# Choosing each token's two experts in two parts: twelve tiles during the attention, four behind it

## The chip, the cores and the metric

One Trainium2 chip, one core of it. A core has TensorE (PE, matrix products, with its weight loads shown as PEld), VectorE (DVE), ScalarE (ACT), GpSimd (POOL) and the queue that issues transfers (SP). The engines run their own instruction streams in order and meet at semaphores. The metric is the device time of one execution in microseconds (us); lower is better.

## The reference, cut to what matters

```python
x = x + attention(_ln_c(x))                    # 8 images of 16 x 16 tokens, 256 features
t = x.reshape(8, 256, 256)
xt = _ln_t(t).reshape(-1, 256)                 # 2048 tokens
scores = jnp.einsum('td,ed->te', xt, gate_w)   # 8 experts
probs = jax.nn.softmax(scores, axis=-1)
expert_weights, expert_indices = jax.lax.top_k(probs, 2)
expert_weights = expert_weights / expert_weights.sum(-1, keepdims=True)
x1 = jax.nn.silu(jnp.einsum('ti,eoi->teo', xt, w1))
x3 = jnp.einsum('ti,eoi->teo', xt, w3)
expert_outs = jnp.einsum('teo,eio->tei', x1 * x3, w2)
sel = jnp.take_along_axis(expert_outs, expert_indices[:, :, None], axis=1)
out = t + jnp.einsum('tai,ta->ti', sel, expert_weights).reshape(t.shape)
```

The attention runs along rows and along columns of each image. The hidden width of an expert is 1024. Everything is float32; the kernel splits each operand of a large product into a high and a low part and adds three products.

## The kernel before, in words

A tile is 128 tokens; there are 16 tiles, two for each image, and a tile's logits are 8 columns of a 128-partition tensor `logits`.

The first stage is a hand-written pipeline over the images. `phase1` calls an engine's `step(i, par, lags)` for i = 0 to 10, and the flags in `lags` say which parts of three successive images are worked on: `NOW` and `LAST` are projection and scores of images i and i-1, `OLD` is the output of image i-2 (DVE adds it into `x_sb` at L843 and takes its moments at L731 and L734), `OLDEST` normalizes image i-3 (POOL computes `rstd`, then `xn2` is written), transposes it, and multiplies it with the gate: PE's `gate`, ACT's `gate_copy` at L621, which writes two tiles of `logits` and counts `gate_ready`. The last two steps are i = 9 (`OLD | OLDEST`) and i = 10 (`OLDEST`). All engines go through the same steps; on each, the order of the code is the order of execution.

Into the last steps the preparation of the first expert's weights is woven, in 12 units: PE transposes (`first_t`), ACT rounds to the high part (`first_hi`, L673), DVE subtracts to get the low part (`first_lo`, L384). `first_t` of unit u writes bank u % 4 and so waits until the low part of unit u-4 is done.

The second stage routes. DVE chooses the two experts of all 16 tiles at once (L897 to L904): largest logit, a tie broken by rank, a one-hot `one`, the largest pushed down in `others`, the second likewise; then `both` (their sum, in another order of its axes) and `behind` (difference of the two logits). A running count over tiles (`incl`, L907) is multiplied on PE with matrices of ones (three rank products), DVE makes out of that each token's slot, then one-hot matrices by quarters (L947 to L951), PE multiplies them to a table of rows (8 products for each quarter), POOL gathers the first tile with an indirect transfer, and PE makes the table of gate weights (L962 is its input). Between these PE runs products without use (`keep_hot`: 32 ahead of the table, 4 between its quarters, 14 and 8 behind). ACT computes `exp2` out of `behind` once its own units 8 to 11 are done, and DVE's `gw_sum` (L915) waits for it.

The third stage runs over the experts and, for each, over its tiles of gathered tokens; PE is its bound.

`ch.link` issues an instruction and makes DVE wait for its end; `ch.mark` only counts it, `ch.wait` waits for all counted. Tensors named with `sb1` belong to the first stage, those named with `sbr` to the second, and the second's lie over the first's, in the order in which they are written down; `wq_sb`, `wk_sb`, `wv_sb`, `wo_sb`, `woT` come first among the first stage's and are read only while the attention's combined weights are made.

Of the kernel before, what the change touches and what calls it, by code (L numbers as in the profile page):

```python
# [21 lines left out]
P = 128  # L22
B, H, W, D = 8, 16, 16, 256
E, I = 8, 1024
K = 2
IMG = H * W
TOK = B * IMG
TT = TOK // P
# [9 lines left out]
TCOLS = TILES_MAX + 2  # L38
# [7 lines left out]
QUART = P // BLK  # L46
SPAN = 64
TABLE_STEP = TT // 4
WARM_UP = 12
WARM_NORM = 6  # L50
WARM_FILL = 16
# [4 lines left out]
NEG = -1e30  # L56
PARTS = 3
PAIR = 2
PAIRS = K * TT // PAIR


ALU = mybir.AluOpType
ACT = mybir.ActivationFunctionType
AX = mybir.AxisListType.X
F32 = mybir.dt.float32
F32R = mybir.dt.float32r
BF16 = mybir.dt.bfloat16
F16 = mybir.dt.float16
# [31 lines left out]
def build(nc, x, Wq, bq, Wk, bk, Wv, bv, Wo, bo, sigma, gate_w, w1, w2, w3, out):  # L100
# [4 lines left out]
    with ctx:  # L105
# [22 lines left out]
        logits = sb("logits", [P, TT, E])  # L128
# [17 lines left out]
        rank_w = sb("rank_w", [P, E])  # L146
# [72 lines left out]
        def sbr(name, shape, dt=F32):  # L219
            return sb(name, shape, dt, rt)  # L220

        lanes1h = sbr("lanes1h", [P, PAIRS, P, PAIR], BF16)
        tile_is = sbr("tile_is", [P, PAIRS, TCOLS, PAIR], F16)
        rows1h = sbr("rows1h", [P, PAIRS, TCOLS, PAIR], F16)
        gates1h = sbr("gates1h", [P, PAIRS, PARTS, TCOLS, PAIR], BF16)
        gw_1 = sbr("gw_1", [P, K * TT])
        gw_2 = sbr("gw_2", [P, K * TT])
        others = sbr("others", [P, TT, E])
        eq = sbr("eq", [P, TT, E])
        rm = sbr("rm", [P, TT])  # L230
        one = sbr("one", [P, K, TT, E])
        both = sbr("both", [P, E, TT], BF16)
        incl = sbr("incl", [P, E, TT], BF16)
        top = sbr("top", [P, K, TT])
        behind = sbr("behind", [P, TT])
        exp2 = sbr("exp2", [P, TT])
        gw_sum = sbr("gw_sum", [P, TT])
        gw = sbr("gw", [P, K, TT])
# [39 lines left out]
        gate_ready, gw_ready, entry_ready, gates1h_ready, gates_mm, rows_ready = map(sem, (  # L278
            "gate_ready", "gw_ready", "entry_ready", "gates1h_ready", "gates_mm", "rows_ready"))
# [445 lines left out]
        def _(dve):  # L725
            ch = Chain(dve, chain_dve, apart)
# [25 lines left out]
            for m in range(M2):  # L752
                last = nc.vector.tensor_scalar(xn[0][:, m, :], x_sb[:, m, :], mv1[:, m, 0:1], rstd1[:, m:m + 1], ALU.subtract, ALU.mult)
# [3 lines left out]
            for c in range(KC):  # L757
                nc.vector.tensor_copy(bq_bc[:, c, :], bq_col[:, c:c + 1].broadcast_to([P, P]))
                last = nc.vector.tensor_copy(bv_bc[:, c, :], bv_col[:, c:c + 1].broadcast_to([P, P]))
# [28 lines left out]
            for c in range(KC):  # L788
                last = nc.vector.tensor_tensor(vo_lo[:, c, 0:D + 1], bank[4 + c][:, 0:D + 1], vo_hi[:, c, 0:D + 1].bitcast(F32),
                                               ALU.subtract)  # L790
# [7 lines left out]
            def step(i, par, lags):  # L798
# [4 lines left out]
                if lags == OLDEST:  # L803
                    dve.wait_ge(last_rstd, 1)
                    dve.wait_ge(xn2_stored[1 - par], (i + par - 2) * 8)
                    for m in range(M2):
                        last = nc.vector.tensor_scalar(xn2[1 - par][:, m, :], x_sb[:, (i - 3) * M2 + m, :], mv2[1 - par][:, m, 0:1],
                                                       rstd2[:, m:m + 1], ALU.subtract, ALU.mult)
                    last.then_inc(xn2_ready, 1)
                    first_lo(4, 8)  # L810
                if lags == OLD | OLDEST:
                    first_lo(2, 3)
                if lags & NOW and lags & LAST:
                    norm_lo(i, par)
                if lags & LAST:
# [4 lines left out]
                    for m in range(M2):  # L820
# [3 lines left out]
                        ins = nc.vector.tensor_tensor_reduce(out=s_row[:, m, :], in0=S[:, m * IMG + m * P:m * IMG + (m + 1) * P],  # L824
                                                             in1=row_bias[:], scale=1.0, scalar=-3e38, op0=ALU.add, op1=ALU.max,
                                                             accum_out=s_max[:, m, 0:1])
# [3 lines left out]
                    for m in range(M2):  # L830
                        ins = nc.vector.tensor_scalar(TOP[m], s_max[:, m, :], cq[:, m, :], -1.0, ALU.add, ALU.mult)  # L831
                    ch.link(ins)
                    for m in range(M2):
                        ins = nc.vector.tensor_scalar(s_neg[:, m, :], TOP[m], cq[:, m, :], None, ALU.add)
# [3 lines left out]
                if lags & OLD:  # L838
                    dve.wait_ge(o_mm, i - 1)
                    dve.wait_ge(xb_ready, i - 1)  # L840
                    for m in range(M2):
                        view = x_sb[:, bass.ds((i - 2) * M2 + m, 1), :].rearrange("p t d -> p (t d)")
                        last = nc.vector.scalar_tensor_tensor(view, O[:, m * D:(m + 1) * D], p_inv[:, m, 1:2], view, ALU.mult, ALU.add)  # L843
# [4 lines left out]
                    moments(range(M2), lambda m: x_sb[:, bass.ds((i - 2) * M2 + m, 1), :].rearrange("p t d -> p (t d)"),  # L848
                            st2, mv2[par], ln2_stats)
                if lags == OLD | OLDEST:  # L850
                    first_lo(3, 4)
                if lags & LAST:
                    dve.wait_ge(p_exp, i)
                    if not lags == NOW | LAST:
# [2 lines left out]
                    for m in range(M2):  # L857
                        ins = nc.vector.tensor_scalar(p_ratio[:, m, :], p_inv[:, m, 0:1], p_sum[:, m, 1:2], None, ALU.mult)  # L858
                    ch.link(ins)
                    for m in range(M2):  # L860
                        own = p_col[:, m, m * P:(m + 1) * P]
                        ins = nc.vector.scalar_tensor_tensor(own, p_row[:, m, :], p_ratio[:, m, :], own, ALU.mult, ALU.add)  # L862
# [3 lines left out]
                if lags & NOW:  # L866
                    dve.wait_ge(q_hi, i + 1)
                    for c in range(KC):
                        ins = nc.vector.scalar_tensor_tensor(qT_lo[:, c, :], Q[:, c * IMG:(c + 1) * IMG], qbias[:, c:c + 1],  # L869
                                                             qT_hi[:, c, :].bitcast(F32), ALU.add, ALU.subtract)  # L870
                    ins.then_inc(q_lo, 1)
                    dve.wait_ge(v_hi_ready, i + 1)
                    for m in range(M2):
                        nc.vector.tensor_scalar(cq[:, m, :], V[m][:, D:D + 1], bqk[:], None, ALU.add)
                        ins = nc.vector.tensor_tensor(v_lo[par][:, m, :], V[m][:, 0:VC], v_hi[par][:, m, :].bitcast(F32), ALU.subtract)  # L875
                    ins.then_inc(v_lo_ready, 1)

            def first_lo(a, b):

                for u in range(a, b):  # L880
                    prep_lo_unit(dve, nc.vector, u, u, 0, FT)
# [1 line left out]
            phase1(dve, step)  # L883


            def over_experts(ap):
                return ap.unsqueeze(2).broadcast_to([P, TT, E])

            dve.wait_ge(gate_ready, B)
            dve.wait_ge(scattered, 16)  # L890
            dve.wait_ge(consts, 2 + 9)


            for k in range(K):
                src = (logits, others)[k]
                if k == 1:
                    ch.link(nc.vector.scalar_tensor_tensor(others[:], one[:, 0], NEG, logits[:], ALU.mult, ALU.add))  # L897
                ch.link(nc.vector.reduce_max(top[:, k, :], src[:], axis=AX))
                ch.link(nc.vector.tensor_tensor(eq[:], src[:], over_experts(top[:, k, :]), ALU.is_ge))
                ch.link(nc.vector.tensor_tensor(eq[:], eq[:], rank_w[:].unsqueeze(1).broadcast_to([P, TT, E]), ALU.mult))  # L900
                ch.link(nc.vector.reduce_max(rm[:], eq[:], axis=AX))
                ch.link(nc.vector.tensor_tensor(one[:, k], eq[:], over_experts(rm[:]), ALU.is_equal))
            ch.mark(nc.vector.tensor_tensor(both[:].rearrange("p e t -> p t e"), one[:, 0], one[:, 1], ALU.add))
            nc.vector.tensor_tensor(behind[:], top[:, 1, :], top[:, 0, :], ALU.subtract).then_inc(second_ready, 1)  # L904
            ch.wait()

            nc.vector.tensor_tensor_scan(incl[:].rearrange("p e t -> p (e t)"), carry[:].rearrange("p e t -> p (e t)"),  # L907
# [36 lines left out]

            for h in range(0, PAIRS, TABLE_STEP):
                r = slice(h, h + TABLE_STEP)
# [12 lines left out]
            for h in range(0, PAIRS, PAIRS // 2):  # L959
                r = slice(h, h + PAIRS // 2)  # L960
                for part in range(PARTS):
                    last = nc.vector.tensor_tensor(gates1h[:, r, part], tile_is[:, r], by_pair(entry[:, part, :], r, TCOLS), ALU.mult)  # L962
# [373 lines left out]
```

## Time and profile before

| | |
|---|---|
| median of 3 runs | 492.4 us (492.17 to 492.42) |
| the profiled execution | 491.6 us |
| its span, first to last instruction | 489.8 us |
| busy: PE, PEld, DVE, ACT, POOL | 454.9, 400.3, 294.4, 209.0, 275.8 us |
| mean granted TensorE clock | 0.963 |
| last logits written by ACT | 103.75 us of the span |
| first product of the third stage | 125.57 us of the span |

The time is that of the whole program; the span leaves out 1.8 us around it. In the rows, a start and a duration stand in us from the span's start; a group's mean is in ns. "[1.59 <-ACT logits L621]" says how long the engine was idle before the instruction, and what ended the wait. PEclk 0.50 is TensorE at 1.2 GHz, 1.00 at 2.4 GHz.

### The profile page before, as it was taken

How to read it: one execution, taken by the hardware profiler on the slowest of the kernel's cores; microseconds unless marked ns; L12 is line 12 of the kernel's file. 1: busy time of each engine (PE TensorE's matmuls, PEld its weight loads, DVE VectorE, ACT ScalarE, POOL GpSimd, SP SyncE). 2: the span in 40 equal slices, each digit the busy share in tenths (PEclk: the TensorE clock that was granted, in tenths of full speed). 3: DMA queues.
4: the chain of work that ended last, by engine and by line, in shares of the span. 5: the costliest groups of instructions: out<-in, count | busy, mean ns of one | idle time of the engine just before them, and what ended most of it. 6: DMA issues, size and time to landing. Idle time of an engine off the chain costs nothing.

```text
span 489.8 us, 10074 instructions
## 1 busy us (share of the span) xinstructions
PE 454.9 (93%) x2895; PEld 400.3 (82%) x2896; DVE 294.4 (60%) x820; ACT 209.0 (43%) x560; POOL 275.8 (56%) x321
## 2 busy tenths in 40 slices
PE   5997999878899999999999999999999999999990
PEld 4997999766788888888878888888888888888870
DVE  4599999679765565566446645664764466444430
ACT  1244655550355455355345534553553355323320
POOL 8186775202467478478527852885687268623221
PEclk9699999859999999999999999999999999999996
DMA  7801121296087179367516841684575111111211
GB/s 235 313 1 47 65 80 51 75 177 121 23 146 149 33 119 166 60 109 132 105 21 107 137 99 21 107 148 88 97 117 118 32 20 28 32 29 24 31 21 11
DMA packets 81288, 42.77 MB, mean 87 GB/s; under 512 B 60808, under 2 KB 79120, under 8 KB 81008
## 3 DMA queue, kind: packets, MB, share of 16 engines
q1 hardware_dynamic: 73728, 32.64, 31.0%
q0 software_dynamic: 7088, 9.84, 11.9%
q8 instruction: 10, 0.16, 0.1%
q14 instruction: 14, 0.11, 0.1%
q10 hardware_dynamic: 448, 0.01, 0.1%
HBM read 33.30 MB, written 9.18 MB: 87 GB/s over the span
## 4 chain that ended last, share of the span: by engine, by line
PE 75%; DVE 16%; issue 3%; DMA 2%; ACT 1%; POOL 1%; SPq 0%; DVEq 0%; POOLq 0%
PE bank L1047 66%; PE bank L1044 10%; DMA wo_sb<-in_L_conv_Wo_dram 2%; DVE st L731 2%; DVE x_sb L843 1%; DVE s_col L821 1%; DVE qT_lo L869 1%; DVE p_col L862 1%; DVE v_lo L875 1%; DVE pT_lo L801 1%; DVE gates1h L962 1%; DVE bank L831 1%; DVE p_ratio L858 1%; DVE xnT_lo L769 1%; DVE lanes1h L947 1%
## 5 line engine op out<-in xcount | busy, mean ns | idle before, releaser
L1047 PE MATMUL bank<-w_hi,xgT_hi 128*128 128x512 f32 x288 | 122.8, 426 | 4.1 <-issue 4.0
L1047 PE MATMUL bank<-w_lo,xgT_hi 128*128 128x512 f32 x288 | 114.0, 396 | 0.0
L1047 PE MATMUL bank<-w_hi,xgT_lo 128*128 128x512 f32 x288 | 113.4, 394 | 0.0
L979 DVE TENSOR_TENSOR hid<-bank,gated 128x256 f32<-128x256 f32 x144 | 60.1, 418 | 79.8 <-ACT gated L691 79.7
L691 ACT ACTIVATE gated<-bank 128x256 f32<-128x256 f32 x144 | 55.4, 385 | 114.1 <-PE bank L1047 113.9
L983 DVE TENSOR_TENSOR hT_lo<-bank,hT_hi 128x256 fp32r<-128x256 f32 x144 | 59.8, 415 | 66.9 <-ACT hT_hi L695 66.9
L569 POOL DMA_INDIRECT out_dram<-y_sb,scatter_idx x36 | 58.0, 1612 | 74.5 <-DVE y_sb L990 56.3
L1047 PE MATMUL bank<-w2T_hi,hT_hi 128*128 128x256 f32 x288 | 87.0, 302 | 0.9 <-DVE hT_lo L983 0.9
L695 ACT ACTIVATE hT_hi<-bank 128x256 fp32r<-128x256 f32 x144 | 55.0, 382 | 75.4 <-PE bank L1044 75.4
L384 POOL TENSOR_TENSOR w_lo<-wT,w_hi 128x512 fp32r<-128x512 f32 x56 | 78.4, 1714 | 11.1 <-ACT w_hi L673 11.1
L1047 PE MATMUL bank<-w2T_lo,hT_hi 128*128 128x256 f32 x288 | 81.0, 281 | 0.0
L1047 PE MATMUL bank<-w2T_hi,hT_lo 128*128 128x256 f32 x288 | 80.9, 281 | 0.0
L1047 PEld LDWEIGHTS bank<-w_hi,xgT_lo 128*128 128x128 f32 x288 | 54.0, 188 | 12.7
L1047 PEld LDWEIGHTS bank<-w_hi,xgT_hi 128*128 128x128 f32 x288 | 54.4, 189 | 11.3 <-issue 6.0
L1004 DVE STREAM_TRANSPOSE wT<-raw 128x512 f32<-128x512 f32 x84 | 56.7, 695 | 9.8 <-issue 9.0
L1047 PEld LDWEIGHTS bank<-w_lo,xgT_hi 128*128 128x128 f32 x288 | 54.6, 190 | 4.7
L1047 PEld LDWEIGHTS bank<-w2T_hi,hT_hi 128*128 128x128 f32 x288 | 54.7, 190 | 2.7 <-DVE hT_lo L983 1.2
L1044 PE MATMUL bank<-ident,hid 128*128 128x128 f32 x288 | 54.9, 272 | 1.2 <-DVE hid L979 1.2
L1047 PEld LDWEIGHTS bank<-w2T_lo,hT_hi 128*128 128x128 f32 x288 | 54.7, 190 | 1.5
L1047 PEld LDWEIGHTS bank<-w2T_hi,hT_lo 128*128 128x128 f32 x288 | 54.5, 189 | 0.0
L553 POOL DMA_INDIRECT xg<-normed_tokens,gather_idx x36 | 36.5, 1015 | 29.0 <-POOL gather_idx L557 29.0
L1044 PEld LDWEIGHTS bank<-ident,hid 128*128 128x128 f32 x288 | 38.9, 140 | 16.2 <-DVE hid L979 2.0
(215 smaller groups left out, 730.7 us busy)
## 6 DMA issues: line engine op xcount, KB each, us to landing
raw<-in_L_ffn_w_dram SPq DMA_DIRECT2D x84, 256.0 KB, 5.0
raw<-in_L_ffn_w_dram SPq DMA_DIRECT2D x3, 1024.0 KB, 13.4
out_dram<-x_sb SPq DMA_DIRECT2D x8, 256.0 KB, 2.1
normed_tokens<-xn SPq DMA_DIRECT2D x8, 256.0 KB, 2.1
x_sb<-in_x_dram SPq DMA_DIRECT2D x2, 512.0 KB, 5.5
x_sb<-in_x_dram SPq DMA_DIRECT2D x1, 1024.0 KB, 10.9
xg<-normed_tokens,gather_idx POOLq DMA_INDIRECT x36, 2.8
out_dram<-y_sb,scatter_idx POOLq DMA_INDIRECT x36, 3.9
```

Source lines behind the costliest of these rows:

```text
L384: ns.tensor_tensor(prep_dst(u, w13_lo[par], w2T_lo[par]), prep_src(u, banks), prep_dst(u, w13_hi[par], w2T_hi[par]).bitcast(F32), ALU.subt ...
L553: pool.indirect_dma_start(out=xg[:], out_offset=None, in_=xn2_dram, in_offset=bass.IndirectOffsetOnAxis(ap=idx, axis=0)).then_inc(gathered ...
L569: pool.indirect_dma_start(out=out, out_offset=bass.IndirectOffsetOnAxis(ap=scatter_idx[:, 0:1], axis=0), in_=y_sb[:], in_offset=None, comp ...
L691: nc.scalar.activation(gated[q % 2][:], UP[q % 2][:, 0:QW], ACT.Silu).then_inc(silu_ready, 1)
L695: nc.scalar.activation(hT_hi[q][:], HT[q % 2][:, 0:QW].rearrange("p (c t) -> p c t", c=QC), ACT.Copy).then_inc(hT_hi_ready, 1)
L731: ins = nc.vector.bn_stats(st[:, t, :], src(t))
L769: nc.vector.tensor_tensor(xnT_lo[par][:], XT[:].rearrange("p (c t) -> p c t", c=KC), xnT_hi[par][:].bitcast(F32), ALU.subtract).then_inc(x ...
L979: nc.vector.tensor_tensor(hid[q % 2][:], UP[q % 2][:, QW:2 * QW], gated[q % 2][:], ALU.mult).then_inc(hid_ready, 1)
L983: nc.vector.tensor_tensor(hT_lo[q][:], HT[q % 2][:, 0:QW].rearrange("p (c t) -> p c t", c=QC), hT_hi[q][:].bitcast(F32), ALU.subtract).the ...
L1004: nc.vector.transpose(dst, src).then_inc(prep_t, 1)
L1044: return nc.tensor.transpose(ps, src, ident[0:n, 0:n])
L1047: return nc.tensor.matmul(ps, lhsT, rhs, start=start, stop=stop)
```

## The change

The selection is cut into `largest`, `second_scores` and `second`, each over a range of tiles. For the first twelve tiles (`EARLY`), the six images whose logits are there by then, they run inside DVE's last two steps: `largest` in step 9 between two units of `first_lo`, `second_scores` in step 9 behind the moments, `second` in step 10 between units 5 and 6. The unit that stood behind the moments (unit 3) moves ahead of the wait for the last image's output. For the last four tiles the same instructions run behind the last logits. DVE gets a wait for six images' logits and for the constants in step 9; the wait for the constants behind the pipeline is dropped, as step 9 has it. The selection's tensors are written down first among the second stage's, so that they lie over the attention's weights instead of tensors that are still in use.

```diff
+EARLY = TT - 4
...
                     last.then_inc(xn2_ready, 1)
-                    first_lo(4, 8)
+                    first_lo(4, 6)
+                    second(slice(0, EARLY))
+                    ch.wait()
+                    first_lo(6, 8)
                 if lags == OLD | OLDEST:
                     first_lo(2, 3)
+                    dve.wait_ge(gate_ready, B - 2)
+                    dve.wait_ge(consts, 2 + 9)
+                    largest(slice(0, EARLY))
+                    first_lo(3, 4)
...
                 if lags == OLD | OLDEST:
-                    first_lo(3, 4)
+                    second_scores(slice(0, EARLY))
...
+            def over_experts(ap, tiles):
+                return ap.unsqueeze(2).broadcast_to([P, tiles, E])
+
+            def first_of(k, src, t):
+
+                n = t.stop - t.start
+                ch.link(nc.vector.tensor_tensor(eq[:, t], src[:, t], over_experts(top[:, k, t], n), ALU.is_ge))
+                ch.link(nc.vector.tensor_tensor(eq[:, t], eq[:, t], rank_w[:].unsqueeze(1).broadcast_to([P, n, E]), ALU.mult))
+                ch.link(nc.vector.reduce_max(rm[:, t], eq[:, t], axis=AX))
+                ch.link(nc.vector.tensor_tensor(one[:, k, t], eq[:, t], over_experts(rm[:, t], n), ALU.is_equal))
+
+            def largest(t):
+                ch.link(nc.vector.reduce_max(top[:, 0, t], logits[:, t], axis=AX))
+                first_of(0, logits, t)
+
+            def second_scores(t):
+                ch.link(nc.vector.scalar_tensor_tensor(others[:, t], one[:, 0, t], NEG, logits[:, t], ALU.mult, ALU.add))
+                ch.link(nc.vector.reduce_max(top[:, 1, t], others[:, t], axis=AX))
+
+            def second(t, last=False):
+                first_of(1, others, t)
+                ch.mark(nc.vector.tensor_tensor(both[:, :, t].rearrange("p e t -> p t e"), one[:, 0, t], one[:, 1, t], ALU.add))
+                ins = nc.vector.tensor_tensor(behind[:, t], top[:, 1, t], top[:, 0, t], ALU.subtract)
+                if last:
+                    ins.then_inc(second_ready, 1)
+                else:
+                    ch.mark(ins)
...
             dve.wait_ge(gate_ready, B)
             dve.wait_ge(scattered, 16)
-            dve.wait_ge(consts, 2 + 9)
-
-
-            for k in range(K):
-                src = (logits, others)[k]
-                if k == 1:
-                    ch.link(nc.vector.scalar_tensor_tensor(others[:], one[:, 0], NEG, logits[:], ALU.mult, ALU.add))
-                ch.link(nc.vector.reduce_max(top[:, k, :], src[:], axis=AX))
...
-            ch.mark(nc.vector.tensor_tensor(both[:].rearrange("p e t -> p t e"), one[:, 0], one[:, 1], ALU.add))
-            nc.vector.tensor_tensor(behind[:], top[:, 1, :], top[:, 0, :], ALU.subtract).then_inc(second_ready, 1)
+            largest(slice(EARLY, TT))
+            second_scores(slice(EARLY, TT))
+            second(slice(EARLY, TT), True)
             ch.wait()
```

## Rows read from the trace of the kernel before

**Rows 1.** The page: busy shares, and the chain that ended last.

```profile
PE 454.9 (93%) x2895; PEld 400.3 (82%) x2896; DVE 294.4 (60%) x820; ACT 209.0 (43%) x560; POOL 275.8 (56%) x321
PE 75%; DVE 16%; issue 3%; DMA 2%; ACT 1%; POOL 1%; SPq 0%; DVEq 0%; POOLq 0%
```

**Rows 2.** Chain that ended last, around the last logits: start us, us, what.

```profile
103.75 0.19 ACT logits L621
...
108.26 0.44 DVE incl L907
108.74 0.42 PE bank L1047 x3
```

**Rows 3.** DVE's instructions in order of time, steps 9 and 10 and routing.

```profile
92.29 0.68 DVE L384 TENSOR_TENSOR w_lo<-bank,w_hi 128x512 fp32r<-128x512 f32 x1
95.83 0.88 DVE L843 SCALAR_TENSOR_TENSOR x_sb<-bank,p_inv,x_sb 128x256 f32<-128x256 f32 x2 [2.85 <-PE bank L1047]
...
97.91 0.66 DVE L384 TENSOR_TENSOR w_lo<-bank,w_hi 128x512 fp32r<-128x512 f32 x1
99.24 0.74 DVE L807 TENSOR_SCALAR xn<-x_sb,mv,rstd 128x256 f32<-128x256 f32 x2 [0.67 <-POOL rstd L496]
99.89 2.48 DVE L384 TENSOR_TENSOR w_lo<-bank,w_hi 128x512 fp32r<-128x512 f32 x4
103.96 0.29 DVE L898 TENSOR_REDUCE top<-logits 128x16 f32<-128x128 f32 x1 [1.59 <-ACT logits L621]
...
107.53 0.69 DVE L903 TENSOR_TENSOR both<-one 128x128 bf16<-128x128 f32 x1
107.86 0.37 DVE L904 TENSOR_TENSOR behind<-top 128x16 f32<-128x16 f32 x1
...
109.46 0.17 DVE L915 TENSOR_SCALAR gw_sum<-exp 128x16 f32<-128x16 f32 x1
...
113.82 0.41 DVE L951 TENSOR_TENSOR rows1h<-tile_is,row_code 128x480 f16<-128x480 f16 x1
```

**Rows 4.** DVE's groups by line and shape, 40 to 130 us: busy us, mean ns.

```profile
L900 DVE TENSOR_TENSOR eq<-eq,rank_w 128x128 f32<-128x128 f32 x2 | 0.6, 292 | 0.1
...
L923 DVE TENSOR_TENSOR t_beg<-t_end,n_f 128x8 f32<-128x8 f32 x1 | 0.2, 166 | 0.0
```

**Rows 5.** ACT in order of time: logits of image 6, units 8 and 11, `exp2`.

```profile
91.85 0.18 ACT L621 ACTIVATE logits<-bank 128x16 f32<-128x16 f32 x1 [0.20 <-PE bank L1047]
...
104.69 0.60 ACT L673 ACTIVATE w2T_hi<-bank 128x512 fp32r<-128x512 f32 x1 [0.76 <-PE bank L1044]
...
107.25 0.60 ACT L673 ACTIVATE w2T_hi<-bank 128x512 fp32r<-128x512 f32 x1 [0.26 <-PE bank L1044]
108.28 0.22 ACT L680 ACTIVATE exp<-behind 128x16 f32<-128x16 f32 x1 [0.43 <-DVE behind L904]
```

**Rows 6.** PE in order of time: units 8 to 11, keep-hot products, gate table.

```profile
103.56 3.65 PE L1044 MATMUL bank<-ident,raw 128*128 128x128 f32 x16
108.74 0.29 PE L1047 MATMUL bank<-incl,ones 128*128 128x128 bf16 x1 [1.52 <-DVE incl L907]
...
109.00 5.33 PE L1047 MATMUL bank<-lane_no,ones 128*128 128x256 bf16 x32
...
122.81 1.47 PE L1047 MATMUL bank<-gates1h,lanes1h 128*128 128x180 bf16 x16 [0.24 <-DVE gates1h L962]
```

**Rows 7.** Stretches of one us: busy times, then PEclk, DMA share, GB/s.

```profile
89.00:90.00 1.00, 0.00 (x0) 0.00 (x0) 0.93 (x7) 1.00 (x4) 0.51 (x2) 1.00 0.63 214
92.00:93.00 1.00, 1.00 (x7) 1.00 (x6) 0.97 (x2) 0.91 (x3) 0.79 (x1) 0.50 0.06 16
...
112.00:113.00 1.00, 1.00 (x9) 0.82 (x8) 0.90 (x6) 0.00 (x0) 0.10 (x1) 0.77 1.13 205
...
117.00:118.00 1.00, 0.84 (x12) 0.54 (x12) 0.97 (x3) 0.00 (x0) 0.00 (x0) 1.00 0.11 24
```

**Rows 8.** POOL in order of time: the first gather.

```profile
120.27 1.20 POOL L553 DMA_INDIRECT xg<-normed_tokens,slot_row  x1 [8.16 <-DVE slot_row L957]
```

More of the change, by code:

```diff
@@ L220, in sbr @@
             return sb(name, shape, dt, rt)
[L222 to L227, printed above, removed]
         others = sbr("others", [P, TT, E])
@@ L235, in build @@
         behind = sbr("behind", [P, TT])
+        lanes1h = sbr("lanes1h", [P, PAIRS, P, PAIR], BF16)
+        tile_is = sbr("tile_is", [P, PAIRS, TCOLS, PAIR], F16)
+        rows1h = sbr("rows1h", [P, PAIRS, TCOLS, PAIR], F16)
+        gates1h = sbr("gates1h", [P, PAIRS, PARTS, TCOLS, PAIR], BF16)
+        gw_1 = sbr("gw_1", [P, K * TT])
+        gw_2 = sbr("gw_2", [P, K * TT])
         exp2 = sbr("exp2", [P, TT])
@@ L883, in _ @@
             phase1(dve, step)
-            def over_experts(ap):
-                return ap.unsqueeze(2).broadcast_to([P, TT, E])
             dve.wait_ge(gate_ready, B)
             dve.wait_ge(scattered, 16)
-            dve.wait_ge(consts, 2 + 9)
-            for k in range(K):
-                src = (logits, others)[k]
-                if k == 1:
-                    ch.link(nc.vector.scalar_tensor_tensor(others[:], one[:, 0], NEG, logits[:], ALU.mult, ALU.add))
-                ch.link(nc.vector.reduce_max(top[:, k, :], src[:], axis=AX))
[L899 to L902, printed above, removed]
-            ch.mark(nc.vector.tensor_tensor(both[:].rearrange("p e t -> p t e"), one[:, 0], one[:, 1], ALU.add))
-            nc.vector.tensor_tensor(behind[:], top[:, 1, :], top[:, 0, :], ALU.subtract).then_inc(second_ready, 1)
+            largest(slice(EARLY, TT))
+            second_scores(slice(EARLY, TT))
+            second(slice(EARLY, TT), True)
             ch.wait()
```

## The prediction

> **What bounds the kernel now.** I read the page's shares first: PE is busy 93% of the span, and the chain that ended last runs through PE for 75% and through DVE for 16% [rows 1]. An average over three stages does not say whether DVE work of four microseconds counts, so I read the chain as a list where this change acts. From the last logits on it leaves PE: ACT writes them at 103.75, and everything up to the running count at 108.26 and the rank products at 108.74 is DVE, one instruction behind the other [rows 2]. DVE's order of time shows what these 4.30 us are: eleven linked instructions from 103.96 to 107.53, then `both` and `behind` until 108.26 [rows 3]. PE idles meanwhile, 1.52 us until the running count is there [rows 6]. So in this stretch a microsecond taken from DVE is one taken from the span, until ACT, PE or DVE's own earlier work is later than the shortened chain.
>
> DVE has room before it: 2.85 us idle ahead of the last image's output at 95.83, and 1.59 us ahead of the last logits [rows 3]. That room must hold what is moved.
>
> **Prices.** The eleven linked steps take (107.53 - 103.96) / 11 = 0.325 us each [rows 3]; the instruction itself 0.292 at 128 columns [rows 4], so the link adds 0.033. At 8 columns the same instruction takes 0.166 [rows 4]: 0.126 us for 120 columns, 1.05 ns a column. A step over four tiles (32 columns) then takes 0.166 + 24 x 1.05 ns = 0.191, with its link 0.225; over twelve tiles (96 columns) 0.258 and 0.292. Both lie between measured shapes, so this is interpolation. The tensors mix columns and tiles (a reduction reads 32 and writes 4), but at 128 columns the reduction's 0.29 equals the others [rows 3, 4].
>
> The Trainium skill speaks against this kind of cut: its page "VectorE: DVE Perf Modes", in the section on the TRN2 errata, says that an instruction reading SBUF pays a fixed latency and that many small tiles pay it each, and its table puts 58 + columns at 0.96 GHz. By the table, as an estimate, 32 columns take 0.094 us and the tail would be some 1.1 us shorter than mine; the row at 8 columns, 0.166, already exceeds that, so the measured fixed part decides: cutting the columns to a quarter takes a third off an instruction, not three quarters.
>
> The one instruction the rows do not price at another width is `both`: 0.69 us at 128 columns, 0.40 more than the others [rows 3, 4]; it alone writes two-byte elements far apart. Either this excess goes with the columns (0.29 at 32, 0.56 at 96), or it is fixed (0.59 and 0.66). The instructions priced above differ by their columns, so I take the first and keep the second for the range. The Trainium skill's page "SBUF — State Buffer", under "Door 1: The DMA port swizzle", says each access that crosses into a new 16-byte line pays a penalty, which also goes by element and gives the first; no run here has shown it.
>
> **Step 9.** DVE's unit 2 runs from 92.29 to 92.97 [rows 3]. The new wait for six images' logits is met: ACT writes those at 91.85 to 92.03 [rows 5]. Behind it stand `largest`, unit 3 and the last image's output. `largest` is 5 x 0.292 = 1.46, to 94.43; unit 3 0.68, to 95.1. PE releases the output at 95.83 [rows 3]: 0.7 us are left, so this is free, and without that cover it would cost 2.1 us. Behind the moments `second_scores`, 2 x 0.292 = 0.58, replaces unit 3's 0.66 at 97.91; DVE waits for POOL's `rstd` until 99.24 either way [rows 3]. Unit 3 early can only help PE's transpose that waits for its bank. No queue of SP or POOL is passed, no DMA moves.
>
> **Step 10.** From 99.89 four units took 2.48, a spacing of 0.60 with a last one of 0.68 [rows 3]. Now units 4 and 5 end so that the next starts at 101.09; four linked steps of 0.292 end at 102.26; `both` with its wait 0.56 + 0.035 (`behind` ends with it [rows 3]) gives 102.85; units 6 and 7 end at 104.13, and, as starts overlap the end before by 0.08, the last selection starts at 104.05. The logits are there at 103.94 [rows 2], and it started at 103.96: **0.09 late**. With the fixed excess of `both` (+0.10) and no overlap (+0.08) it is 0.27 late. PE waits for units 6 and 7 before its transposes of units 10 and 11; it starts unit 8 at 103.56 [rows 6], ACT's copies come 0.85 apart (107.25 - 104.69 over three) [rows 5], so PE wants them at 105.3 and 106.1, over a microsecond after they are done.
>
> **The tail.** 11 x 0.225 = 2.48, then `both` with its link 0.33, against 0.73 now: 2.80 instead of 4.30. The running count starts at 104.05 + 2.80 = 106.86 instead of 108.26: **1.40 earlier**. With the fixed excess the tail is 3.10, and with the late start the gain is 0.92.
>
> What is late next? PE: its transposes end at 107.21 [rows 6], the ranks are wanted at 106.86 + 0.48 = 107.34; free by 0.13. ACT: its unit 11 ends at 107.85, and `exp2` is behind it in its queue, so it ends at about 108.0 to 108.1 instead of 108.50 [rows 5]. `gw_sum` is wanted at 109.46 - 1.40 = 108.06 [rows 3]: a wait of 0 to 0.05. ACT thus caps the gain near 1.4 whatever the small instructions cost. I take **1.35**.
>
> Everything behind hangs on this chain: ranks, slots, one-hots, tables, the first gather, which POOL starts at 120.27 after 8.16 us of waiting for DVE [rows 8]. The raw weights' transfers, which do not move, have died down by then (DMA share 0.11 at 117 to 118 us [rows 7]), so a gather at 118.9 meets nothing. The third stage starts earlier and is otherwise the same. The new places of the tensors issue no instruction and cost nothing; `lanes1h` and its neighbours slide by 2.8 KB a partition.
>
> **Sum.** The profiled execution took 491.6, its span 489.8 and 1.8 around it; 491.6 - 1.35 = 490.25. The median of the runs is 0.8 above that execution, so the median should be 492.4 - 1.35 = **491.05**, 0.27% less. About 0.2%, 0.98 us, is what a measurement of this kernel can tell from no change.
>
> **Rivals.** (a) *The small instructions keep most of their cost.* `both` holds its 0.40 at any width and nothing overlaps: gain 0.92, so 492.4 - 0.92 = 491.5, within 0.2%. For it: the row has one width only. Against: everything else goes by columns. At its extreme, 0.325 a step at any width, the start is 0.5 late and the tail 4.30: 492.9; the row at 8 columns excludes that.
>
> (b) *The keep-hot run becomes the bound.* Its 32 products begin at 109.00 at clock 0.50 and the clock rises in the stretch 112 to 113 (mean 0.77) [rows 6, 7], so at about 112.46. With s for a product at full clock, (112.46 - 109.00) / 2s + (114.33 - 112.46) / s = 32, s = 0.112. Now they begin at 107.6; if the rise moves with them they end 1.4 earlier, if it stays where it is, 4.86 / 0.224 = 21.7 are done by then and the other 10.3 take 1.15, to 113.6 instead of the wanted 114.23 - 1.40 = 112.83 [rows 3]. The first quarter is then 0.8 late, but a quarter's PE work is about 0.7 and DVE's 1.36, so two quarters on it is caught up. Only a rise past 114 loses the gain: about 492.3.
>
> (c) *The clock falls in the tables: slower.* PE's idle 1.52 us ahead of the ranks shrinks to 0.13 [rows 6]; with so little pause the clock could rise at once, the 32 products take 3.6 us, end at 111.2, and PE stands still until 112.83. After a pause like that (PE idle for the whole stretch 89 to 90) the clock was 0.50 at 92 to 93 [rows 7]. The two halves of the gate table take 1.47 us each at full clock, with 0.24 between them [rows 6]; at half clock each takes 1.47 more, the first loses 1.47 - 0.24 = 1.23 and the second 1.47: 2.7 lost against 1.35 won, 493.75. It decides against the change once more than 1.35 us are lost to the low clock there. Against: PE is busy about half of the time in these stretches before, and the clock stays at 1.00 (117 to 118 [rows 7]).
>
> (d) *The edit does nothing.* If something outside this chain set the tables' start, the time would stay at 492.4. The chain shows no such step, and POOL's 8.16 us wait for DVE speaks against it; I give it a share of (b).
>
> **Chances.** Forecast 0.72, with its own range 490.7 to 491.5; a part of 0.05 has a gain under 0.98. (a) 0.14, (b) with (d) 0.06, (c) 0.08. Faster by over 0.2%: 0.72 - 0.05 = 0.67; within: 0.05 + 0.14 + 0.06 = 0.25; slower: 0.08. Leaving out (c) and the far end of (b) the range is 490.6 (all of the start's lateness gone and runs 0.3 apart) to 492.1.
>
> **What would show it.** In the changed kernel's order of time: five short instructions at about 93 us with the output at 95.83 unmoved; six at 101.1; the first over four tiles at 104.0 to 104.2; steps of 0.22 to 0.23; `both` near 0.29; the running count near 106.9; `gw_sum` near 108.1; the clock at 1.00 from 113 on; the first product of the third stage about 1.35 earlier. Wrong would be a last selection starting past 104.5, `both` near 0.6, steps above 0.25, or a granted clock under 1.00 after 114.

## The result, and the profile after

The changed kernel took 490.44 us in the median (488.86 to 491.17, 22 runs) and the kernel before, beside it, 491.39 (489.69 to 493.17, 22 runs): ratio 0.9979, 95% interval 0.9969 to 0.9989. It is faster: the medians lie 0.95 us apart, and the ratio makes it 0.21%, about 1.0 us. The forecast was 491.05 with a range down to 490.6; the measured time lies 0.16 us below that lower end. The three runs from which the forecast started (492.17 to 492.42) are among the 22 and lie near the top of what the unchanged kernel does.

The page of the changed kernel, in the lines that answer to [rows 1]; the span was 489.0 us:

```profile
PE 452.0 (92%) x2895; PEld 398.8 (82%) x2896; DVE 295.3 (60%) x833; ACT 208.7 (43%) x560; POOL 275.7 (56%) x321
PE 74%; DVE 17%; issue 3%; DMA 2%; ACT 1%; POOL 1%; SPq 0%; DVEq 0%; POOLq 0%
```

DVE has 13 instructions more. Its order of time in steps 9 and 10 and in the tail, to be held against [rows 3]:

```profile
93.92 0.24 DVE L898 TENSOR_REDUCE top<-logits 128x12 f32<-128x96 f32 x1
...
95.35 0.69 DVE L385 TENSOR_TENSOR w_lo<-bank,w_hi 128x512 fp32r<-128x512 f32 x1
96.86 0.88 DVE L851 SCALAR_TENSOR_TENSOR x_sb<-bank,p_inv,x_sb 128x256 f32<-128x256 f32 x2 [0.81 <-PE bank L1069]
...
98.78 0.25 DVE L735 BATCH_NORM_AGGREGATE mv<-st 128x2 f32<-128x6 f32 x2
98.94 0.23 DVE L902 SCALAR_TENSOR_TENSOR others<-one,logits 128x96 f32<-128x96 f32 x1
...
100.34 0.73 DVE L808 TENSOR_SCALAR xn<-x_sb,mv,rstd 128x256 f32<-128x256 f32 x2 [0.88 <-POOL rstd L497]
100.99 1.28 DVE L385 TENSOR_TENSOR w_lo<-bank,w_hi 128x512 fp32r<-128x512 f32 x2
...
103.34 0.58 DVE L907 TENSOR_TENSOR both<-one 128x96 bf16<-128x96 f32 x1
...
103.98 1.29 DVE L385 TENSOR_TENSOR w_lo<-bank,w_hi 128x512 fp32r<-128x512 f32 x2
105.19 0.18 DVE L898 TENSOR_REDUCE top<-logits 128x4 f32<-128x32 f32 x1
105.40 0.19 DVE L892 TENSOR_TENSOR eq<-logits,top 128x32 f32<-128x32 f32 x1
...
107.64 0.29 DVE L907 TENSOR_TENSOR both<-one 128x32 bf16<-128x32 f32 x1
...
107.97 0.42 DVE L929 TENSOR_TENSOR_SCAN incl<-carry,both 128x128 bf16<-128x128 f32 x1
```

In this execution the first five short instructions fit ahead of the last image's output (0.81 us of idle time are left), the next two ahead of POOL's `rstd`. The tail takes 107.97 - 105.19 = 2.78 us instead of 4.30 [rows 3]. But it starts at 105.19, and its logits had been there since 103.75, as ACT's order of time shows:

```profile
103.57 0.18 ACT L622 ACTIVATE logits<-bank 128x16 f32<-128x16 f32 x1 [1.15 <-PE bank L1069]
...
107.03 0.60 ACT L674 ACTIVATE w2T_hi<-bank 128x512 fp32r<-128x512 f32 x1 [0.21 <-PE bank L1066]
107.99 0.22 ACT L681 ACTIVATE exp<-behind 128x16 f32<-128x16 f32 x1 [0.36 <-DVE behind L908]
```

Before the change DVE waited 1.59 us for ACT there [rows 3]; now ACT's logits wait 1.44 us for DVE. The stretches of one microsecond say why they came early (after the busy times: PEclk, DMA share, GB/s):

```profile
101.00:102.00 1.00, 0.66 (x4) 0.42 (x4) 1.00 (x3) 0.18 (x1) 0.00 (x0) 1.00 0.02 6
104.00:105.00 1.00, 1.00 (x7) 1.00 (x6) 1.00 (x2) 0.49 (x1) 0.00 (x0) 0.50 1.28 240
117.00:118.00 1.00, 0.47 (x6) 0.18 (x4) 0.89 (x3) 0.00 (x0) 0.00 (x0) 1.00 1.14 238
```

In this execution TensorE was at 2.4 GHz (1.00) through the last image's transposes and gate; in the profiled execution of the kernel before it was at 1.2 GHz from 98.8 to 112.5, past the gate and the whole selection [rows 7 has the rise].

### The profile page after: what moved, and what is told of

Its sections match the earlier page's. It is cut to its first block, busy times and chain, and to the rows that moved or that the text cites. A ratio compares the mean times of both kernels' runs of the same rounds, so it can differ in the third digit from the quotient of the medians.

```text
span 489.0 us, 10090 instructions
## 1 busy us (share of the span) xinstructions
PE 452.0 (92%) x2895; PEld 398.8 (82%) x2896; DVE 295.3 (60%) x833; ACT 208.7 (43%) x560; POOL 275.7 (56%) x321
## 3 DMA queue, kind: packets, MB, share of 16 engines
q0 software_dynamic: 7088, 9.84, 12.0%
HBM read 33.30 MB, written 9.18 MB: 87 GB/s over the span
## 4 chain that ended last, share of the span: by engine, by line
PE 74%; DVE 17%; issue 3%; DMA 2%; ACT 1%; POOL 1%; SPq 0%; DVEq 0%; POOLq 0%
PE bank L1069 65%; PE bank L1066 10%; DMA wo_sb<-in_L_conv_Wo_dram 2%; DVE st L732 2%; DVE x_sb L851 1%; DVE s_col L829 1%; DVE p_col L870 1%; DVE qT_lo L877 1%; DVE v_lo L883 1%; DVE gates1h L984 1%; DVE pT_lo L802 1%; DVE bank L839 1%; DVE xnT_lo L770 1%; DVE p_ratio L866 1%; DVE lanes1h L969 1%
```

## The experiments

Stages of different executions can't be compared by their start in the span, since the first stage ends at times up to 2.4 us apart. So each trace is read from one landmark, the aggregate of the last image's moments (in DVE's step 9). The table gives it and, in us behind it, the last logits (ACT), the tail's start, the running count, `gw_sum` and the third stage's first product; the last column is the first `hid` (DVE's gated product in the first expert) behind that product. What happens ahead of the landmark, in step 9, does not show in the table.

| trace | aggregate | logits | tail | count | gw_sum | product | hid |
|---|---|---|---|---|---|---|---|
| before | 97.75 | 6.00 | 6.21 | 10.51 | 11.71 | 27.82 | 3.77 |
| before, again | 96.84 | 5.33 | 5.55 | 9.84 | 11.04 | 27.15 | 3.77 |
| unit 3 early | 98.72 | 4.81 | 5.03 | 9.32 | 10.42 | 26.52 | 3.77 |
| 13 memsets | 99.25 | 6.00 | 6.22 | 10.52 | 11.62 | 27.90 | 3.41 |
| changed | 98.78 | 4.79 | 6.41 | 9.19 | 10.28 | 26.39 | 3.40 |
| changed, again | 98.41 | 6.07 | 6.39 | 9.19 | 10.40 | 26.51 | 3.40 |
| changed, third | 98.62 | 6.07 | 6.39 | 9.17 | 10.27 | 26.38 | 3.41 |
| no tail | 97.90 | 5.61 | none | 6.71 | 9.85 | 26.16 | 3.63 |
| units behind | 97.54 | 5.61 | 6.39 | 9.17 | 10.37 | 26.48 | 3.41 |
| second in step 9 | 97.65 | 5.23 | 5.45 | 8.24 | 9.34 | 25.46 | 3.41 |
| second in step 9, again | 98.14 | 5.87 | 6.09 | 8.89 | 10.11 | 26.41 | 3.41 |
| both moves | 97.37 | 5.27 | 5.48 | 8.27 | 9.48 | 25.59 | 3.40 |

**The kernel before, again.** No edit.

> Nothing is changed: the kernel before, once more. Theory A (the forecast's absolute time missed because single executions of one and the same kernel lie 3 us apart, through TensorE's granted clock being at half level in other stretches from execution to execution): ratio 1.000 with an interval of about 0.2%, times between 489.7 and 493.2, and a trace whose half-clock stretches lie elsewhere than 98.9 to 112.5; counted from the aggregate of the last image's moments, the last logits start 4.8 later where the clock is at 1.00 then and 6.0 later where it is at 0.50, and the running count follows the logits by 4.5 either way. Theory B (the chip of the first three runs was a slower one): the trace has the same half-clock stretches and times within 0.3 us of each other.

Median 491.25 (489.87 to 492.56, 12 runs), ratio 1.0004 (0.9985 to 1.0023) to more runs of the same kernel. In its trace, ACT's logits, DVE's tail start, and two stretches of the clock:

```profile
102.17 0.18 ACT L621 ACTIVATE logits<-bank 128x16 f32<-128x16 f32 x1 [1.75 <-PE bank L1047]
```

```profile
102.39 0.29 DVE L898 TENSOR_REDUCE top<-logits 128x16 f32<-128x128 f32 x1 [0.92 <-ACT logits L621]
```

```profile
99.00:100.00 1.00, 0.66 (x4) 0.42 (x4) 1.00 (x3) 0.28 (x2) 0.00 (x0) 1.00 0.01 5
101.00:102.00 1.00, 1.00 (x7) 1.00 (x6) 0.47 (x1) 0.00 (x0) 0.00 (x0) 0.50 0.84 195
```

The clock falls at about 100.7, 3.9 us behind the aggregate; in the first trace at 98.8, 1.1 behind it. The logits come 0.67 sooner, and the unchanged kernel, whose DVE waits for them (0.92 us of idle time), passes that on to its running count in full. Its half-clock stretches before are others too: 12 to 18.8 and 42.7 to 46.1 here, 10.1 to 20.3 and 92 to 95.4 in the first trace. Theory A holds. The Trainium skill's page "TensorE: Matmul & The Clock Gate", in its Part 1, says the watch on PE's activity runs free of the kernel's start and that the cold part of one kernel differs from run to run; these two traces of one kernel agree.

**The changed kernel, again.** No edit.

> The changed kernel, once more. Theory A (the tail of the selection is 2.8 instead of 4.3 us, and DVE's own queue sets when it starts): counted from the aggregate of the last image's moments, the tail starts 6.3 to 6.5 later whatever the clock does, the running count 9.1 to 9.3, the first product of the third stage 26.3 to 26.5 (27.8 before, at half clock). Ratio 0.996 to 0.999. Theory B (the changed trace was faster because its clock happened to stay high from 99 to 103): in a trace with the clock low there the first product comes 27.5 or more behind that aggregate, and the ratio is 1.000.

Ratio 0.9985 (0.997 to 1.0, so by itself not told from no change); on another occasion, beside the second expert's move below, 0.9979 (0.9961 to 0.9996), from this expectation:

> The changed kernel beside the next one on one chip. Theory A (the tail starts 6.4 behind the last image's aggregate at any clock): 0.9975 to 0.999 of the kernel before; tail start 6.3 to 6.5, first product of the third stage 26.3 to 26.6 behind the aggregate.

ACT and DVE in the first of these traces:

```profile
104.48 0.18 ACT L622 ACTIVATE logits<-bank 128x16 f32<-128x16 f32 x1 [1.97 <-PE bank L1069]
...
107.98 0.60 ACT L674 ACTIVATE w2T_hi<-bank 128x512 fp32r<-128x512 f32 x1 [0.26 <-PE bank L1066]
108.48 0.21 ACT L681 ACTIVATE exp<-behind 128x16 f32<-128x16 f32 x1
```

```profile
104.80 0.18 DVE L898 TENSOR_REDUCE top<-logits 128x4 f32<-128x32 f32 x1
...
107.60 0.42 DVE L929 TENSOR_TENSOR_SCAN incl<-carry,both 128x128 bf16<-128x128 f32 x1
108.53 0.17 DVE L934 TENSOR_SCALAR n_i<-bank 128x8 int32<-128x8 f32 x1 [0.50 <-PE bank L1069]
...
108.81 0.17 DVE L937 TENSOR_SCALAR gw_sum<-exp 128x16 f32<-128x16 f32 x1
```

Here the clock was low and the logits came at 6.07, 1.28 later than in the first trace of the changed kernel; the tail started at 6.39 all the same (table). DVE's own queue sets it. Theory A holds: 26.39, 26.51 and 26.38 at either clock. From the aggregate to the end of the span the three traces took 390.18 to 390.29, the four with the unchanged tail 390.58 to 392.05. ACT comes close to being a cap: `exp2` directly follows unit 11 without a wait and ends at 108.69, 0.12 ahead of `gw_sum`. That `gw_sum` is 0.12 later than in the first trace comes from PE: with the rank products at half clock, DVE's `n_i`, which reads them, starts 0.93 behind the running count instead of 0.81, and `gw_sum` stands 0.28 behind `n_i` in both.

**Unit 3 early, alone.**

```diff
 if lags == OLD | OLDEST:
-    first_lo(2, 3)
+    first_lo(2, 4)
...
-if lags == OLD | OLDEST:
-    first_lo(3, 4)
```

> The kernel before with one thing of the change: unit 3's low part ahead of the wait for the last image's output instead of behind the moments; the whole selection stays behind the last logits. Theory A (the gain is the shortened tail): tail 4.30 as before, ratio 1.000, first product 4.5 + 17.3 behind the last logits. Theory B (the gain is that PE's transposes of unit 3 no longer wait and keep the clock high): the clock stays at 1.00 from the aggregate on to the last logits, these come 4.8 instead of 6.0 behind the aggregate, and the time falls by 0.5 to 1.2 us, most of the change's gain.

Ratio 0.9995 (0.9976 to 1.0014). The trace had the clock high and the logits at 4.81, as theory B wanted, but the time does not follow: over the 12 runs no gain can be told from none. The changed kernel moves the same unit and still had late logits in two of its traces, so unit 3 does not decide the clock. The tail is 4.30. This trace shows what the average is made of: with the clock high the *unchanged* selection reaches its running count at 9.32, 0.13 behind the changed one.

**No tail.** This kernel leaves out the selection of the last four tiles. In step 10, behind `second`:

```diff
+old, new = slice(4, 8), slice(EARLY, TT)
+ch.mark(nc.vector.tensor_copy(one[:, :, new], one[:, :, old]))
+ch.mark(nc.vector.tensor_copy(both[:, :, new], both[:, :, old]))
+nc.vector.tensor_copy(behind[:, new], behind[:, old]).then_inc(second_ready, 1)
+ch.wait()
...
-largest(slice(EARLY, TT))
-second_scores(slice(EARLY, TT))
-second(slice(EARLY, TT), True)
-ch.wait()
```

> The changed kernel without a selection of the last four tiles: their choice is copied from tiles 4 to 7 in step 10 (three copies), so the 13 instructions of the tail are gone; the experts still have 36 tiles. The output for those 512 tokens is another. Theory A (behind the tail, PE's transposes of units 8 to 11 and ACT's copies of them with exp2 behind are late next, within 0.1 to 0.5 us): the running count moves up by about 2 us against the changed kernel, but gw_sum only to ACT's end of unit 11 plus 0.25, about 9.9 to 10.4 behind the last image's aggregate; the time is less than 0.6 us under the changed kernel. Theory B (nothing else is near the path): gw_sum 2.5 us earlier than in the changed kernel, the time 2.5 us under it.

Ratio 0.9975 (0.9958 to 0.9993), 0.16 us less than the changed kernel beside it (489.83 against 489.99). DVE, PE and ACT:

```profile
104.61 0.41 DVE L930 TENSOR_TENSOR_SCAN incl<-carry,both 128x128 bf16<-128x128 f32 x1
107.24 0.17 DVE L935 TENSOR_SCALAR n_i<-bank 128x8 int32<-128x8 f32 x1 [2.22 <-PE bank L1070]
...
107.75 0.17 DVE L938 TENSOR_SCALAR gw_sum<-exp 128x16 f32<-128x16 f32 x1
```

```profile
103.33 3.66 PE L1067 MATMUL bank<-ident,raw 128*128 128x128 f32 x16
106.78 0.31 PE L1070 MATMUL bank<-incl,ones 128*128 128x128 bf16 x1
```

```profile
107.02 0.60 ACT L674 ACTIVATE w2T_hi<-bank 128x512 fp32r<-128x512 f32 x1 [0.26 <-PE bank L1067]
107.51 0.21 ACT L681 ACTIVATE exp<-behind 128x16 f32<-128x16 f32 x1
```

The running count is 2.5 earlier, and `gw_sum` stands 3.14 behind it instead of 1.1 to 1.2. It waits for `exp2`, which waits in ACT's queue behind unit 11, but without that wait it would come only 0.23 sooner (0.28 instead of 0.51 behind `n_i`): PE starts the rank products only when its transposes of units 8 to 11 are done, so `n_i` itself comes 2.63 behind the count instead of 0.92 (at half clock). Theory A holds. As long as those units stand where they are, the tail's remaining 2.8 us are worth 0.42 to 0.55 at `gw_sum` and 0.22 to 0.35 at the first product, since the clock fell in the tables here.

**The second expert's choice in step 9.** It takes 1.17 us out of DVE's step 10.

```diff
                     largest(slice(0, EARLY))
                     first_lo(3, 4)
+                    second_scores(slice(0, EARLY))
...
                 if lags == OLD | OLDEST:
-                    second_scores(slice(0, EARLY))
+                    first_of(1, others, slice(0, EARLY))
...
             def second(t, last=False):
-                first_of(1, others, t)
...
             second_scores(slice(EARLY, TT))
+            first_of(1, others, slice(EARLY, TT))
```

> The changed kernel with its choice of the second expert for the first twelve tiles moved out of step 10 as far as it fits: second_scores ahead of the wait for the last image's output, the four linked steps behind the moments; only both and behind stay in step 10, so DVE reaches the tail 1.17 us earlier, about 5.2 behind the last image's aggregate instead of 6.4. Theory A (DVE's queue sets the tail's start, so logits that come early at full clock are lost): the tail starts 0.22 behind the last logits or at 5.2 behind the aggregate, whichever is later; gw_sum comes at the later of the tail's start plus 3.87 and the last logits plus 4.35 (ACT's units and exp2), 9.2 to 10.4 instead of 10.3 to 10.4; time 0 to 1.1 us under the changed kernel from execution to execution, 0.5 in the mean. Theory B (the tail always waits for the logits): no change, ratio to the kernel before as for the changed kernel.

Ratio 0.9961 (0.9945 to 0.9977, 7 runs). DVE in its trace:

```profile
103.10 0.18 DVE L899 TENSOR_REDUCE top<-logits 128x4 f32<-128x32 f32 x1
...
105.89 0.42 DVE L930 TENSOR_TENSOR_SCAN incl<-carry,both 128x128 bf16<-128x128 f32 x1
```

The tail starts 0.22 behind the logits, at 5.45 where the changed kernel's 6.4 stood, and the first product comes 0.92 to 1.05 sooner. Theory A holds for the mechanism. How much it is worth was tried again:

> The changed kernel with the second expert's choice in step 9, once more, beside the changed kernel on one chip. Theory A: tail start 0.22 behind the last logits, first product 25.4 to 26.6 behind the aggregate, 0 to 1.1 us under the changed kernel by the clock at the last image's gate, 0.996 to 0.9975 of the kernel before. Theory B (its earlier ratio was the chance of few runs): the changed kernel's ratio within 0.05%.

0.9976 (0.9955 to 0.9996), beside 0.9979 for the changed kernel on the same occasion: 490.33 against 490.57, no difference that these runs can tell, as theory B had it. In that trace DVE waits for the logits again, now with the clock low:

```profile
104.23 0.19 DVE L899 TENSOR_REDUCE top<-logits 128x4 f32<-128x32 f32 x1 [0.69 <-ACT logits L622]
```

and the clock fell once more in the tables, to 0.50 from 114.6 to 118 (PE in order of time):

```profile
113.08 0.40 PE L1070 MATMUL bank<-rows1h,lanes1h 128*128 128x60 f16 x8 [1.67 <-DVE rows1h L974]
...
117.17 0.58 PE L1070 MATMUL bank<-rows1h,lanes1h 128*128 128x60 f16 x8
117.57 1.89 PE L1070 MATMUL bank<-lane_no,ones 128*128 128x256 bf16 x14
120.09 1.46 PE L1070 MATMUL bank<-gates1h,lanes1h 128*128 128x180 bf16 x16 [0.63 <-DVE gates1h L985]
```

This is rival (c) at work, behind 1.67 us in which PE waited for the one-hots, at a price of 0.18 in the last quarter: the clock is back before the gate table. A wait of 1.64 in the same place (two traces of the changed kernel, unit 3 early, this version's first trace) brought no fall. In this second trace the move also cost time ahead of the landmark: DVE, with two more instructions to do, took up the last image's output 1.17 us late (see the next experiment). By its two ratios the version is as fast as the changed kernel or faster; which of the two stays open.

**Units 8 to 11 behind the ranks.**

```diff
 if lags == OLDEST:
-    first_t(8, UNITS)
...
-keep_hot(HOT_RANK)
+first_t(8, UNITS)
+keep_hot(HOT_RANK // 2)
...
-first_hi(8, UNITS)
 act.wait_ge(second_ready, 1)
 nc.scalar.activation(exp2[:], behind[:], ACT.Exp).then_inc(e_exp, 1)
 nc.scalar.activation(fetched[:, 1:2], ident[0:1, 0:1], ACT.Silu)
+first_hi(8, UNITS)
```

> The changed kernel with PE's transposes of units 8 to 11 behind the rank products, in place of 16 of the 32 keep-hot products, and ACT's copies of them behind exp2. Theory A (DVE's queue comes first, PE and ACT only cap what is gained beyond it): the tail starts 6.4 behind the aggregate as before the move, gw_sum 10.25 instead of 10.28 to 10.40; time within 0.2 us of the changed kernel, unless the granted clock is lower in the tables because PE has paused before the ranks. Theory B (PE's transposes and ACT's units were the bound already): gw_sum 0.5 us or more earlier.

Ratio 0.9981 (0.9968 to 0.9994): as the changed kernel. Tail start 6.39, `gw_sum` 10.37 with the rank products at half clock. Theory A: PE and ACT were not what bound it.

This trace shows something that the table hides: the work moved into step 9 is not always free. Here TensorE was at full clock while it made the last image's output. PE's last product for it, and DVE:

```profile
94.68 0.29 PE L1069 MATMUL bank<-v_hi,pT_lo 128*128 128x256 f32 x1
```

```profile
95.03 0.69 DVE L385 TENSOR_TENSOR w_lo<-bank,w_hi 128x512 fp32r<-128x512 f32 x1
95.63 0.87 DVE L851 SCALAR_TENSOR_TENSOR x_sb<-bank,p_inv,x_sb 128x256 f32<-128x256 f32 x2
```

The same in the second trace of the kernel before, also at full clock there:

```profile
94.60 0.29 PE L1047 MATMUL bank<-v_hi,pT_lo 128*128 128x256 f32 x1
```

```profile
94.93 0.88 DVE L843 SCALAR_TENSOR_TENSOR x_sb<-bank,p_inv,x_sb 128x256 f32<-128x256 f32 x2 [1.34 <-PE bank L1047]
```

DVE takes the output up 0.95 us behind the start of PE's last product, instead of 0.33, because unit 3 is still running: it is 0.62 late, and the aggregate with it. The trace without a tail shows the same 0.95 at full clock. In the three traces of the changed kernel TensorE was at half clock there, PE was done later, and the work fitted with 0.55 to 0.81 us to spare.

**Both moves.**

> Both moves at once: the second expert's choice in step 9, and units 8 to 11 of PE and ACT behind the ranks. Theory A: tail start as with the first move alone, gw_sum at tail start plus 3.85 with no cap by ACT, 9.1 to 10.15 behind the aggregate; 0.6 to 0.8 us under the changed kernel in the mean, about 0.9965 to 0.9975 of the kernel before, if the clock in the tables stays at 1.00. Theory B (the caps do not matter): the same as with the first move alone.

Ratio 0.9962 (0.9945 to 0.9978), beside 0.9961 for the first move alone in the same set; tail 5.48, `gw_sum` 9.48. Theory A's larger gain did not show. In the first trace of the first move alone nothing capped `gw_sum` (1.10 behind the count), so the units' move had nothing to gain there; here the rank products ran at half clock, and `gw_sum` stands 1.21 behind the count.

**Thirteen memsets.** The kernel before with

```diff
+unused = sb("unused", [P, 13])
...
     first_lo(2, 3)
+    dve.wait_ge(consts, 2 + 9)
+    for n in range(13):
+        ch.link(nc.vector.memset(unused[:, n:n + 1], 0.0))
```

> The kernel before with 13 linked memsets of one column each (and a wait) put into DVE's 2.85 us of idle time ahead of the last image's output; they write a tensor that nothing reads. The changed kernel has 13 more DVE instructions, and in both of its traces DVE's entry into the first expert's code costs 0.05 instead of 0.41 us without any wait shown, so its first hid comes 3.40 instead of 3.77 us behind the third stage's first product. Theory A (where the code stands in DVE's instruction stream decides that): 3.40 here too, ratio about 0.9993. Theory B (it follows from the changed selection itself): 3.77 here, ratio 1.000. The tail takes 4.30 either way.

The chain that ended last, at DVE's entry into the first expert (start us, us, what), in the kernel before:

```profile
127.63 0.41 issue
128.04 0.02 DVEq L996
```

and in the one with the memsets:

```profile
129.21 0.05 issue
129.26 0.02 DVEq L1000
```

In the changed kernel it is 0.05 too. `hid` comes at 3.41, with the selection untouched: theory B is out. That the place in the instruction stream decides, theory A, fits but is not shown, since the edit also adds a wait and a tensor; with three instructions more (no tail) the entry costs 0.05 as well, and 0.23 appears just ahead of it (`hid` 3.63). Ratio 0.998 (0.9964 to 0.9996); the 0.36 us alone would give 0.9993, inside that interval. By its ratio this kernel can't be told from the changed one. Its trace can: the count comes at 10.52, and from the aggregate to the end of the span it took 392.05, as much as the first trace of the kernel before. Its 0.36 us are lost on the way: first product to end takes 364.15, against 364.06 to 364.23 in the three traces with `hid` at 3.77 and 363.78 to 363.83 in those of the changed kernel. Where they go is open.

## Why the prediction was wrong

**The step that failed is the last one, the sum onto a time**: "the median should be 492.4 - 1.35 = 491.05". It took three runs 0.25 us apart for the level of the kernel. The 22 runs, with these three among them, lie from 489.69 to 493.17 with a median of 491.39, 1.0 lower; other sets of the same kernel have medians from 491.12 to 492.20. That three runs agreed was chance. The range's lower end allowed runs 0.3 apart; 490.44 lies 0.16 below it. From 491.39 the same forecast would have been 490.04, 0.40 too low: the gain was too large as well.

**The gain, 1.35 against 0.95 measured** (0.5 to 1.5 by the interval). That 1.35 lies inside the interval is partly luck: three terms were wrong, and not all in the same direction. Two of them come from reading a time of one execution as fixed.

- "The logits are there at 103.94" was read as a fixed time. It is one of several: logits come 4.8 to 6.1 behind the aggregate by the granted clock, and the profiled execution was one of the latest. The unchanged kernel's count follows them (four traces with the unchanged tail: 9.32 to 10.52, mean 10.05), the changed one's does not (9.17 to 9.19). The average gain at the count is 10.05 - 9.18 = 0.87 in these few traces, not 10.51 - 9.19 = 1.32, and DVE is late by 0.1 (logits at 6.07) to 1.4 us (at 4.79): the forecast 0.09 holds for late logits alone. That early logits would find DVE busy was shown by the second expert's move.
- "PE releases the output at 95.83 [rows 3]: 0.7 us are left, so this is free" was read from an execution at half clock there. At full clock PE releases it 2.63 us behind DVE's `pT_lo` (the instruction ahead of unit 2 in step 9), not 4.15 as in that execution, and the output is 0.62 late (units behind, no tail).
- The 0.36 us at DVE's entry into the first expert was not foreseen at all; the memsets show that it does not need the changed selection. In the changed kernel's three traces most of it lasts to the end: the third stage takes 363.80 in the mean, 364.13 in the three traces with `hid` at 3.77.

0.87 + 0.36 = 1.23 behind the landmark. How often step 9 takes 0.62 of it back is not known; it did in two of the five traces with the changed kernel's step 9, which as an estimate leaves 1.23 - 0.25 = 0.98.

**Prices: right.** Steps over four tiles 0.19 and 0.225 with their links, over twelve 0.26 and 0.29, as interpolated. `both` 0.292 at 32 columns and 0.582 at 96 (forecast 0.29 and 0.56): the excess goes by columns, and rival (a) is out. The table of the Trainium skill's page "VectorE: DVE Perf Modes" would have given 0.094 for 32 columns; the measured 0.19 decides. The same section says that this row falls short and gives (N + 151) / 0.96 ns for an fp32 `tensor_tensor`, as an estimate 0.191 us at 32 columns; the traces agree with that.

**Step 9: right at half clock only**, as said above. **Step 10: right.** `rstd` let DVE go on 1.56 behind the aggregate (1.49 before), and the tail starts 6.39 to 6.41 behind the aggregate (forecast 104.05 - 97.75 = 6.30). The tail took 2.78 (2.80). The running count at 9.17 to 9.19 (9.11), the first product at 26.38 to 26.51 (forecast 27.82 - 1.35 = 26.47).

**What is late next: right in the main.** PE and ACT stand close behind the shortened tail. In the traces of the changed kernel neither holds up `gw_sum`: at low clock `exp2` ends 0.12 ahead of it, where the forecast had a wait of 0 to 0.05. With the tail gone ACT is the last to be ready, by 0.23, and PE the next.

**Rivals.** (b) did not come: in the three traces of the changed kernel PE waits 0.71 to 1.64 us for the first quarter's one-hots, the keep-hot run being over. (c) came in three traces of twelve (no tail, the memsets, the second expert's move again), but its price was wrong: 0.2, not 2.7, because the clock was back ahead of the gate table. No trace of the changed kernel itself shows it.

## What to carry to other kernels

Read more than one execution before calling a time the kernel's: if stretches at half clock move from run to run, so does whatever releases your chain, and a gain worked out against a late release is the gain of that execution only. Work moved into another engine's wait fills that wait at its present length; ask what happens when the wait is shorter, since the filled engine then becomes the bound (here DVE's wait for the last image's output was 2.85 us in one execution and 1.34 in another). A landmark inside the trace makes executions comparable, but it hides a delay that moves the landmark itself. And after shortening a chain, look at what stands in each queue ahead of the next consumer: here only about half a microsecond of the 2.8 us left in the tail counted at `gw_sum`, as PE's and ACT's queues stood.

## What the runs showed of the hardware

An elementwise DVE instruction that writes two-byte elements 32 bytes apart cost 0.10, 0.32 and 0.40 us more at 32, 96 and 128 columns than one that writes four-byte elements in a row: about 3.2 ns a column. Thirteen instructions more in DVE's stream, of either of two kinds, changed an unexplained stop at a loop's entry from 0.41 to 0.05 us; what exactly decides it was not tried. The changed kernel's time spread less: 489.25 to 491.28 in its third set against 489.49 to 493.78 for the kernel before beside it, which fits a tail that no longer follows the clock.
